# Batches of sums in equal shares, and transposes placed behind them, in a pairwise-interaction kernel

## What was changed

A group's visits are cut into equal shares, the number of visits over four, rounded. In TensorE's and ScalarE's loops sums now stand ahead of turns. From the tenth block of the first part on, a block is turned at the visit at which a batch of sums is due, the last such within eight visits before its latest time. The first four blocks of the second and third part are turned with the last four batches due by two visits ahead of that part's first. The embeddings are kept in 26 slots in place of 40, the weights of layer one are loaded after the last turn into the gather ring's buffers, the layers' outputs lie in `y`, and the ring of `diag` has three buffers.

```diff
-K_RING, RAW_RING, Y_RING, PRODS, DIAG_RING = 4, 8, 8, 3, 2
+K_RING, RAW_RING, Y_RING, PRODS, DIAG_RING = 4, 8, 8, 3, 3
+KEPT = 26
...
 def batches_of(visits):
     batches = []
-    for v, steps in enumerate(visits):
-        if not batches or len(batches[-1]) == BATCHED or steps[0] % (GROUP // 2) == 0:
-            batches.append([])
-        batches[-1].append(v)
+    for g in range(GROUPS):
+        mine = [v for v, steps in enumerate(visits) if 2 * steps[0] // GROUP == g]
+        shares = max(1, round(len(mine) / BATCHED))
+        batches += [mine[len(mine) * i // shares:len(mine) * (i + 1) // shares] for i in range(shares)]
     return batches
...
+SUMS_DUE = [batch[-1] + LAG for batch in BATCHES]
+def turn_due(b):
+    part, n = divmod(b, BLOCKS)
+    latest = FIRST[b] - LEAD
+    if part and n < 4:
+        return [d for d in SUMS_DUE if d <= FIRST[part * BLOCKS] - 2][n - 4]
+    with_sums = [d for d in SUMS_DUE if latest - 8 <= d <= latest]
+    return with_sums[-1] if b >= BLOCKS // 2 and with_sums else latest
+TURN = [turn_due(b) for b in range(NPARTS * BLOCKS)]
...
-            sp.dma_start(w1_sb[:, :, :], w1).then_inc(small_in, 16)
...
+            sp.wait_ge(block_turned, NPARTS * BLOCKS)
+            sp.dma_start(w1_sb, w1).then_inc(w1_in, 16)
...
             for v in range(NVISITS):
-                while turns < NPARTS * BLOCKS and FIRST[turns] - LEAD <= v:
+                while sums < NBATCH and SUMS_DUE[sums] <= v:
+                    sum_batch(sums)
+                    sums += 1
+                while turns < NPARTS * BLOCKS and TURN[turns] <= v:
                     turn(turns)
                     turns += 1
-                while sums < NBATCH and BATCHES[sums][-1] + LAG <= v:
-                    sum_batch(sums)
-                    sums += 1
                 product(v)
...
+                if h and h * BLOCKS + n >= KEPT:
+                    was = h * BLOCKS + n - KEPT
+                    act.wait_ge(y_ready, max(...) + 1)
+                act.copy(emb_of[:, kept(h, n), cols], turned[:, 0:width]).then_inc(emb_ready, 1)
```

More of the change, by code:

```diff
@@ L126, in build @@
         raw = sb("raw", [P, RAW_RING, TPH, P])
-        emb = sb("emb", [P, HALVES, BLOCKS, HALF])
+        emb_of = sb("emb", [P, KEPT, HALF])
         diag = sb("diag", [P, DIAG_RING, 2, HALF])
@@ L131, in build @@
         z = sb("z", [P, HALVES, GROUPS, HALF])
-        w1_sb = sb("w1_sb", [P, GROUPS, HID1])
+        w1_sb = raw[:, :, :, :].rearrange("p r t c -> p (r t c)")[:, 0:GROUPS * HID1].rearrange(
+            "p (g n) -> p g n", g=GROUPS)
         w2_sb = sb("w2_sb", [P, HID1 // P, HID2])
@@ L136, in build @@
         b2_sb = sb("b2_sb", [P, HID2 // P])
-        h1 = sb("h1", [P, HID1 // P, HALF])
-        h2 = sb("h2", [P, HID2 // P, HALF])
-        out_sb = y[0:1, 0, :, :].rearrange("p f c -> p (f c)")
+        h1 = y[:, 0:2, :, :].rearrange("p s f c -> p (s f) c")
+        h2 = y[:, 2, :, :]
+        out_sb = y[0:1, 3, :, :].rearrange("p f c -> p (f c)")
         prod = [ctx.enter_context(nc.psum_tensor(f"prod{i}", [P, 2, HALF], F32)) for i in range(PRODS)]
@@ L147, in build @@
         small_in = sem("small_in")
+        w1_in = sem("w1_in")
         gathered = [sem(f"gathered{i}") for i in range(RAW_RING)]
@@ L164, in gathers_into, with kept @@
             return 32 * sum(len(place(i // BLOCKS)[2]) for i in range(b % RAW_RING, b + 1, RAW_RING))
+        def kept(h, n):
+            return (h * BLOCKS + n) % KEPT
         block = ctx.enter_context(nc.Block())
@@ L241, in product @@
                             rows = slice(EMBED * f, EMBED * (f + 1))
-                            last = pe.matmul(acc[:, f, to], w[rows, :], emb[rows, h, n, cols], start=True, stop=True,
+                            last = pe.matmul(acc[:, f, to], w[rows, :], emb_of[rows, kept(h, n), cols], start=True, stop=True,
                                              tile_position=(EMBED * f, 0))
@@ L249, in product @@
                                 last = pe.matmul(acc[out_rows, f, to], w[rows, out_rows],
-                                                 emb[rows, h, n - 3 + 2 * f + r, cols],
+                                                 emb_of[rows, kept(h, n - 3 + 2 * f + r), cols],
                                                  start=True, stop=True, tile_position=(EMBED * f, EMBED * r))
@@ L283, in _ @@
                 sums += 1
-            pe.wait_ge(small_in, 16 * 6)
+            pe.wait_ge(small_in, 16 * 5)
+            pe.wait_ge(w1_in, 16)
             banks = [prod[i][:, f, :] for i in range(PRODS) for f in range(2)]
@@ L323, in save_block @@
                          turned[rows, 0:width]).then_inc(diag_saved, 1)
-                act.copy(emb[:, h, n, cols], turned[:, 0:width]).then_inc(emb_ready, 1)
+                if h and h * BLOCKS + n >= KEPT:
+                    was = h * BLOCKS + n - KEPT
+                    act.wait_ge(y_ready, max(v for v, (p, steps) in enumerate(VISITS) for s in steps
+                                             if PARTS[p][0] < HALF and was in STEPS[s][1:]
+                                             or STEPS[s][0] == "diag" and STEPS[s][1] - was in range(4)
+                                             and PARTS[p][0] < HALF) + 1)
+                act.copy(emb_of[:, kept(h, n), cols], turned[:, 0:width]).then_inc(emb_ready, 1)
             def save_z(i):
@@ L333, in _ @@
             turns, groups = 0, 0
-            for v in range(NVISITS + LAG + 1):
-                while turns < NPARTS * BLOCKS and FIRST[turns] - LEAD <= v:
+            for v in range(NVISITS):
+                while groups < NPARTS * GROUPS and SUMS_DUE[last_batch(groups)] <= v:
+                    save_z(groups)
+                    groups += 1
+                while turns < NPARTS * BLOCKS and TURN[turns] <= v:
                     save_block(turns)
                     turns += 1
-                while groups < NPARTS * GROUPS and BATCHES[last_batch(groups)][-1] + LAG <= v:
-                    save_z(groups)
-                    groups += 1
+            while groups < NPARTS * GROUPS:
+                save_z(groups)
+                groups += 1
             banks = [prod[i][:, f, :] for i in range(PRODS) for f in range(2)]
             accs = 0
-            act.wait_ge(small_in, 16 * 6)
+            act.wait_ge(small_in, 16 * 5)
             for h in range(HALVES):
@@ L366, in _ @@
                 if kind == "full":
-                    e = emb[:, h, m:m + two, cols].unsqueeze(1).to_broadcast([P, 2, two, width])
+                    e = emb_of[:, kept(h, m):kept(h, m) + two, cols].unsqueeze(1).to_broadcast([P, 2, two, width])
                 else:
```

## The computation

```python
e = jnp.stack([tbl_0[ids[:, 0]], ..., tbl_39[ids[:, 39]]], axis=1)
p, q = e[:, row], e[:, col]                      # all pairs row < col
z = jnp.einsum('bpk,epk,bpe->bp', p, kernel, q)  # kernel: (64, 780, 64)
h = jnp.concatenate([z, dense_ctx], axis=1)
h = jnp.maximum(h @ W_top1 + b_top1, 0.0)        # 796 -> 512
h = jnp.maximum(h @ W_top2 + b_top2, 0.0)        # 512 -> 256
y = h @ W_top3                                   # 256 -> 1
```

## Where the time went without the edit

| | before |
|---|---|
| time, median of 3 (lowest, highest) | 694.85 us (694.5, 695.57) |
| the profiled execution: time, span | 696.16 us, 694.4 us |
| TensorE matmuls busy | 658.6 us, 95% of the span |
| VectorE busy; mean of one product with `e` | 455.6 us, 66%; 1.186 us |
| ScalarE busy, GpSimd busy | 71.2 us, 302.3 us |
| chain that ended last, by engine | TensorE 93%, GpSimd 3% |
| of it: products L242, sums L267, layer one L294, turns L221 | 51%, 27%, 10%, 4% |

### Profiler output for the unedited kernel

One profiled execution on the slowest core, in us unless ns is written; L12 is line 12 of the kernel. 1 busy time (PEld: TensorE's weight loads), 2 busy tenths in 40 slices (PEclk: granted clock), 3 DMA queues, 4 the chain that ended last, 5 costly groups with the idle time before them and its releaser, 6 DMA issues.

```text
span 694.4 us, 12045 instructions
## 1 busy us (share of the span) xinstructions
PE 658.6 (95%) x5052; PEld 325.1 (47%) x5052; DVE 455.6 (66%) x407; ACT 71.2 (10%) x156; POOL 302.3 (44%) x324
## 2 busy tenths in 40 slices
PE   0499999999999999999999999999999999999997
PEld 0256666666566666666433333333333333334342
DVE  0257787777677777778678788788888888760000
ACT  1111010100211100100311100100000001001111
POOL 6777777332577777764777777700000000000000
PEclk9989999999999999999999999999999999999999
DMA  7133444333333334434222222311111111000000
GB/s 249 45 84 103 122 112 114 99 105 94 98 104 109 112 115 118 121 99 112 79 67 65 67 82 64 83 42 45 51 39 58 42 55 38 20 1 0 1 0 0
DMA packets 29094, 52.31 MB, mean 75 GB/s; under 512 B 8529, under 2 KB 8657, under 8 KB 28914
## 3 DMA queue, kind: packets, MB, share of 16 engines
q1 hardware_dynamic: 18802, 41.04, 18.7%
q0 software_dynamic: 10240, 10.51, 7.1%
HBM read 51.51 MB, written 0.00 MB: 74 GB/s over the span
## 4 chain that ended last, share of the span: by engine, by line
PE 93%; POOL 3%; issue 1%; ACT 1%; DMA 1%; DVE 0%
PE prod L242 51%; PE zsum L267 27%; PE prod L294 10%; PE turned L221 4%; POOL raw L206 3%; PE prod L249 2%; DMA idx<-ids 0%; ACT h L349 0%; DMA raw<-tbl,idx 0%; ACT emb L324 0%; ACT diag L322 0%; DVE y L372 0%; ACT y L353 0%
## 5 line engine op out<-in xcount | busy, mean ns | idle before, releaser
L372 DVE TENSOR_TENSOR y<-prod,emb 128x1024 f32<-128x1024 f32 (+1 forms) x392 | 443.6, 1186 | 156.3 <-PE prod L242 155.7
L242 PE MATMUL prod<-emb,kw 64*128 64x256 f32 (+1 forms) x2280 | 373.4, 465 | 0.3
L206 POOL DMA_INDIRECT raw<-tbl,idx x320 | 302.1, 944 | 148.3 <-issue 93.6
L242 PEld LDWEIGHTS prod<-emb,kw 64*128 64x128 f32 x2280 | 209.6, 188 | 149.4 <-DVE y L372 71.9
L267 PE MATMUL zsum<-y,cst 128*32 128x256 f32 (+1 forms) x2340 | 197.1, 457 | 1.5 <-DVE y L372 1.4
L267 PEld LDWEIGHTS zsum<-y,cst 128*32 128x32 f32 x2340 | 67.9, 110 | 111.0 <-issue 54.4
L322 ACT COPY diag<-turned 64x256 f32<-64x256 f32 (+1 forms) x60 | 26.2, 437 | 411.2 <-PE turned L221 411.2
L221 PE MATMUL turned<-cst,raw 128*128 128x128 f32 x160 | 32.0, 304 | 28.6 <-DMA raw<-tbl,idx 26.0
L294 PE MATMUL prod<-z,w_sb 128*128 128x512 f32 x112 | 48.6, 594 | 0.0
L221 PEld LDWEIGHTS turned<-cst,raw 128*128 128x128 f32 x160 | 16.9, 145 | 55.9 <-issue 41.3
L294 PEld LDWEIGHTS prod<-z,w_sb 128*128 128x128 f32 x112 | 21.1, 190 | 27.5 <-issue 27.5
(11 more groups left out here) (3 smaller groups left out, 0.3 us busy)
## 6 DMA issues: line engine op xcount, KB each, us to landing
kw<-kstream SPq DMA_DIRECT2D x117, 320.0 KB
raw<-tbl,idx POOLq DMA_INDIRECT x320
w_sb<-w SPq DMA_DIRECT2D x1, 1792.0 KB
w_sb<-w SPq DMA_DIRECT2D x1, 512.0 KB
idx<-ids SPq DMA_DIRECT2D x1, 160.0 KB, 2.9
cst<-consts SPq DMA_DIRECT2D x1, 95.0 KB, 2.8
z<-dense_t SPq DMA_DIRECT2D x1, 64.0 KB
w_sb<-w SPq DMA_DIRECT2D x1, 1.0 KB
```

The source lines that it names most:

```text
L206: pool.indirect_dma_start(raw[:, slot, i, EMBED * f:EMBED * (f + 1)], None, tables[field], bass.IndirectOffsetOnAxis(ap=idx[:, t, field:fi ...
L242: last = pe.matmul(acc[:, f, to], w[rows, :], emb[rows, h, n, cols], start=True, stop=True, tile_position=(EMBED * f, 0))
L372: dve.tensor_tensor(y[:, v % Y_RING, :, used].rearrange("p f (k c) -> p f k c", k=two), prod[v % PRODS][:, :, used].rearrange("p f (k c) - ...
```

## Timing with the edit

Change in run time: -0.45%.

| | before | after |
|---|---|---|
| time, median of 10 (lowest, highest) | 695.36 us (694.43, 695.7) | 691.91 us (690.88, 693.71) |
| ratio, 95% interval | | 0.9955 [0.9943, 0.9967] |
| the profiled execution: time, span | 696.16, 694.4 us | 691.13, 689.3 us |
| chain by engine | TensorE 93%, GpSimd 3%, issue 1%, ScalarE 1%, DMA 1% | TensorE 90%, GpSimd 4%, issue 2%, ScalarE 1%, VectorE 1%, DMA 1% |
| TensorE matmuls busy | 658.6 us | 649.5 us |

The kernel became faster by 3.45 us, less than a third of the 10.9 us that were forecast, and the time lies above the stated range. TensorE's busy time fell by 9.1 us, but the span of the profiled executions only by 5.1. So part of what was taken off TensorE's queue came back as waiting.

What follows compares the result with a forecast made beforehand. TensorE was taken to bound the kernel, busy 658.6 us of 694.4. The terms 3.4 + 6.4 + 1.6 + 1.5 - 2 gave 10.9 us gained, so 684.0 us, range 680.0 to 689.0.

Steps and rivals of the forecast that it cites:

- Fewer batches: In the two 256-wide parts: five batches fewer in each, saving 0.34 us per batch in runs of sums and products, 3.4 us.
- Turns behind sums: The rule moves 50 of 60 turns; 32 splits of product runs go at 0.20 us each, 6.4 us gained.
- Waits for ScalarE: Where parts meet: turns' 2.6 us of waiting for ScalarE's copies goes, less one double turn early in part two; net 1.6.
- Stalls for VectorE: Runs of five visits without a turn stall briefly, VectorE needing 1.2 us a visit against TensorE's 0.87; 2 us lost.
- A first batch inside the gather's wait: Early on, a turn waited 2.8 us for its gather; the first batch now runs inside that wait, 1.5 us gained.
- New storage and the late load: First-layer weights load late, but some 20 visits ahead of their use: nothing either way.

## Review

### Why the gain was a third of the forecast

The change took off TensorE's queue about what was forecast, and its rule for the turns put more than half of that back, as turns that wait until ScalarE has copied the turn before them. That is the main cause. With three turns moved so that no two stand behind one sum, and nothing else altered, the kernel took 685.6 us, 6.3 us less than the changed kernel's 691.9. That is 9.9 us below its own reference of 695.5, near the 10.9 that had been forecast.

A ledger shows the terms. It adds up TensorE's queue of one profiled execution of each kernel, behind the uneven start: from the turn of block 10 (blocks and visits are counted from 0, and the new places behind sums begin with this block), at visit 25 of 407, to the last run of sums. The batch due at visit 25 is left out in every kernel. A run counts from its start to the start of the next, so waits behind a run are in it. "Shares alone" is the kernel before with nothing but the equal shares, "new turns alone" the changed kernel with the old cut into batches, "one turn a sum" the changed kernel with three turns moved:

| us (runs) | before | shares alone | new turns alone | after | one turn a sum |
|---|---|---|---|---|---|
| products | 351.1 (138) | 350.3 (131) | 348.8 (105) | 346.9 (95) | 346.1 (96) |
| sums | 176.3 (104) | 174.1 (94) | 176.3 (104) | 174.1 (94) | 174.2 (94) |
| turns | 25.1 (48) | 25.1 (48) | 28.2 (45) | 28.5 (45) | 22.8 (50) |
| together | 552.5 | 549.5 | 553.3 | 549.5 | 543.0 |

- **Fewer batches, forecast 3.4 us: right in the total, by luck in its terms.** With the equal shares alone the kernel took 692.2 us, 3.35 us less than the kernel before, ratio 0.9953 [0.9936, 0.9969]. Ten runs less of sums at 0.14 us and ten of products at 0.20 were to give 1.4 and 2.0; in the ledger sums fell by 2.2 and products by 0.8. Each of the ten lone batches had taken 0.56 us, and the runs that took their steps in became longer by at most 0.42.
- **Turns behind sums, forecast 6.4 us for 32 splits of product runs: right in the number of splits.** With the new places of turns alone, 33 product runs are gone (138 to 105), which would be 6.6 us at 0.20 each. The products' time fell by only 2.3 us, and by 3.7 without the 1.4 us that 28 products lost to a low clock; stalls, below, took the rest. The Trainium skill, "TensorEngine Tiling (Array Packing)", section "Tiling Modes", says that changing the tiling mode drains TensorE. Products, turns and sums here use different tiles, and the measured 0.20 us for each split is in line with that; no run shows that the drain is what costs it.
- **Waits for ScalarE, forecast 1.6 us of gain: the step that failed.** It took the early turns of a part's first four blocks as spread over four sums, and saw only one double turn. But turns are issued in block order, and the part's last block had a later visit than the first of the four, which so queued up behind it: three turns behind one sum, at the end of part one and of part two. All turns share one PSUM bank, and each waits for ScalarE's two copies of the one before: 0.94 us where that block is 256 wide (copies of 0.37 us each) and 1.37 where it is 512 (0.58 and 0.59). The idle time of these waits went from 2.6 to 5.2 us, and the turns' time in the ledger from 25.1 to 28.5: 3.4 us lost where 1.6 was to be gained. A turn that waits costs more than its idle time: in the triple at 160.70 us they start 1.38 and 1.35 us apart, against the 0.22 that two more instructions add to a run of turns where none waits (0.37 us for two, 0.59 for four).
- **The clock behind a triple: not foreseen.** TensorE's granted clock fell from 1.00 to 0.50 (2.4 to 1.2 GHz) behind the pause of one of the two triples: 28 products took 4.57 us after the second triple of the changed kernel, 4.98 after the first with the new turns alone, and 3.60 at full clock. In the changed kernel's profile that is 1.3 us, of which 0.35 lies in the last turn. The low clock did not follow every triple: each of these two profiles has one with it and one without. The changed kernel's ten spread over 2.8 us, those with a mean granted clock of 0.993 near 693.7 us and the one with 0.998 at 690.9; without the triples four executions stayed at 0.998 and within 1.15 us, around 685.6. So at the same mean clock, by that one execution, 5.3 of the 6.3 us remain, which leaves about 1 us to the clock; that the lower means come from the triples is argued from the two profiles alone. The Trainium skill, "TensorE: Matmul & The Clock Gate", section "HAM oscillation — how this bites in real kernels", tells of a kernel in which a wait of TensorE took its clock down, so that the work behind started slow. The granted 0.50 from 316 us on agrees, and the first triple of the same execution, behind which the clock stayed at 1.00, shows that it need not come.
- **Dose.** With one of the two triples taken away the kernel took 689.3 us. Without the rule for a part's first four blocks, which makes both, it took 688.5: that part of the change cost 3.4 us. Both were timed on another chip, where the kernel before took 694.9 us; set against that, the two are worth 2.1 and 2.9 us. What pays is the turn behind a sum, one at a time: over the shares alone it is worth 692.2 - 685.6 = 6.6 us. As written it is worth nothing (696.0 us with the new turns alone, ratio 0.9999 [0.9988, 1.001]).
- **Stalls for VectorE, forecast 2 us of loss: right mechanism, too small.** Between the kernel before and the one with one turn a sum, 42 product runs fewer should give 8.4 us at 0.20 each; products fell by 5.0. The other 3.4 us are stalls, of which the shares alone show 0.6 (7 runs fewer are worth 1.4, and 0.8 came). Of the 3.4, 1.3 are sums that wait for VectorE's `y` (2.7 us in all, against 1.4 before). The rest, by difference, lies in longer runs: one of 36 products took 4.65 us where 4.10 was its work. That VectorE is what these runs wait for is argued from its 1.19 us a visit against 0.87, and from the profile, which puts the weight loads of that run at 231.97 and 233.10 us down to waits of 0.43 and 0.40 for `y`; no run took its work away.
- **A first batch inside the gather's wait, forecast 1.5 us: mostly not there.** Early turns go at the pace of the gathers: after the change they start at 30.05, 35.12 and 40.08 us, 5 us apart, so work pulled ahead of one turn only lengthens the wait for the next. The ledger leaves out the start, and its differences (3.0, 3.0 and 9.5 us for the change, the shares and one turn a sum) miss the medians' (3.45, 3.35, 9.9) by 0.3 to 0.5 us. That is all that is left for the start, and it is within the intervals of the ratios, which are 0.8 to 1.2 us to either side.
- **New storage and the late load, forecast nothing: right.** Alone they gave 695.0 us, ratio 0.9999 [0.9989, 1.0008].

The forecast's sum with the measured terms, for one turn a sum, has from the ledger 5.0 us (products), 2.1 (sums) and 2.3 (turns), 9.4 together against 9.9 between the medians. The changed kernel has 0.8 us more in products and 5.7 more in turns, 6.5 in all, against 6.3 between the medians.

The miss of the changed kernel itself, 10.9 - 3.45 = 7.45 us, falls into three. Batches, splits and stalls were to bring 3.4 + 6.4 - 2 = 7.8 us and brought 6.4, and the low clock is 1.0 of the difference; that the rest nearly agrees owes something to luck, as sums gained more and stalls cost more than forecast. The waits for ScalarE missed by 5.0 us, and the start by 1.0.

### What to carry to other kernels

Where a rule gives each item its own due time and the queue issues in item order, list the times in that order: an item due early waits for any before it that is due late, and they come out in one lump. Steps that share one buffer with another engine must not stand next to each other, for each then waits out the other engine's whole work on the buffer. And a pause on TensorE can cost twice, once as the wait and once as the low clock behind it, which also shows as a wider spread of the executions.

### What the hardware showed that was not expected

- In the middle of a kernel whose TensorE is 94% busy, three turns with waits between them took the granted clock to 0.50. From the first turn to the products behind the last it was 3.1 us at the end of part one and 3.9 to 4.3 at the end of part two, and the low clock followed one of the two. It was the second in the changed kernel's profile (0.50 from 316 to 319 us) and the first in that of the new turns alone (0.52 from 167 to 170).
- The same low clock in the gathers' pauses of the first 45 us goes with shifts of whole profiled executions. The kernel before and the same with the new storage spent the same 556.2 us from block 10's turn to the layers, and their profiled spans lay 1.8 us apart, while the measured times agreed, ratio 0.9999 [0.9989, 1.0008].
- The executions of the kernel before fall into two groups by their mean granted clock. Of 19, seven with 0.998 took 694.4 to 694.8 us, and twelve with 0.995 took 695.3 to 696.0. A median moves with how many of each it is taken over, by about 1 us, which is as much as the smaller effects here.
